# G of each batch from one-head products on 64 rows of the array, in place of products with a block matrix of the keys

**Profiler page.** One profiled execution on the slowest core, in us unless ns is written; L12 is line 12 of the kernel. 1 busy time (PEld: TensorE's weight loads), 2 busy tenths in 40 slices (PEclk: granted clock), 3 DMA queues, 4 the chain that ended last, 5 costly groups with the idle time before them and its releaser, 6 DMA issues.

```text
span 397.9 us, 8212 instructions
## 1 busy us (share of the span) xinstructions
PE 384.1 (97%) x2688; PEld 354.8 (89%) x2688; DVE 296.4 (74%) x648; ACT 311.9 (78%) x1367; POOL 288.6 (73%) x284
## 2 busy tenths in 40 slices
PE   8999999999999999999999999999999999999993
PEld 6686979999999989999999889999999889999983
DVE  6573778788687777876887687868887777787874
ACT  2465666999988748999898558998979569989982
POOL 8285169579965896689865896688955895789864
PEclk9999999999999999999999999999999999999998
DMA  6981981116460170228440170137440330322001
GB/s 208 398 283 69 337 276 74 63 67 142 111 217 34 30 283 15 65 65 202 135 153 15 53 263 14 68 108 172 129 156 2 89 119 20 122 77 79 27 15 41
DMA packets 29580, 47.71 MB, mean 120 GB/s; under 512 B 10465, under 2 KB 22626, under 8 KB 29538
## 3 DMA queue, kind: packets, MB, share of 16 engines
q1 hardware_dynamic: 28816, 46.45, 36.2%
q10 hardware_dynamic: 722, 0.74, 0.5%
HBM read 40.44 MB, written 6.74 MB: 119 GB/s over the span
## 4 chain that ended last, share of the span: by engine, by line
PE 75%; DVE 8%; ACT 7%; POOL 3%; DMA 3%; SPq 2%; issue 1%; POOLq 0%; DVEq 0%; ACTq 0%
PE bank L352 21%; PE bank L353 21%; PE bank L354 20%; PE bank L516 8%; DMA fs<-in_wv 3%; ACT attn L722 2%; PE bank L428 1%; ACT fs L753 1%; PE bank L462 1%; PE bank L380 1%; POOL xrow L1220 1%; POOL fs L1206 1%; PE bank L416 1%; SPq L307 1%; ACT kh_all L694 1%
## 5 line engine op out<-in xcount | busy, mean ns | idle before, releaser
L753 ACT ACTIVATE fs<-fs,negmax 128x77 f32<-128x77 f32 x496 | 172.4, 354 | 17.0 <-DVE negmax L990 12.5
L1206 POOL TENSOR_TENSOR fs<-fs,rsum 128x616 f32<-128x616 f32 x62 | 75.6, 1219 | 52.8 <-DVE rsum L1001 52.8
L753 ACT ACTIVATION_READ_ACCUMULATOR fs<-fs,negmax 128x1 f32 x496 | 95.7, 193 | 0.0
L1200 POOL TENSOR_TENSOR fs<-fs,rb 128x1232 f32<-128x1232 f32 x32 | 90.9, 2848 | 0.0
L352 PE MATMUL bank<-vo_hi,pt_hi 128*128 128x256 f32 x310 | 89.6, 289 | 0.0
L353 PE MATMUL bank<-vo_lo,pt_hi 128*128 128x256 f32 x310 | 86.7, 280 | 0.0
L354 PE MATMUL bank<-vo_hi,pt_lo 128*128 128x256 f32 x310 | 86.6, 280 | 0.0
L985 DVE SCALAR_TENSOR_TENSOR fs<-fs,bank 128x462 f32<-128x462 f32 (+1 forms) x96 | 55.4, 578 | 30.7 <-PE bank L354 28.5
L352 PE MATMUL bank<-g_hi,x1T_hi 128*128 128x462 f32 (+1 forms) x192 | 71.8, 374 | 0.0
L353 PE MATMUL bank<-g_lo,x1T_hi 128*128 128x462 f32 (+1 forms) x192 | 67.1, 349 | 0.0
L354 PE MATMUL bank<-g_hi,x1T_lo 128*128 128x462 f32 (+1 forms) x192 | 66.9, 348 | 0.0
(11 more groups left out here) (169 smaller groups left out, 761.5 us busy)
## 6 DMA issues: line engine op xcount, KB each, us to landing
fs<-in_fside SPq DMA_DIRECT2D x32, 616.0 KB, 4.0
xT_sb<-in_xT SPq DMA_DIRECT2D x4, 1024.0 KB, 6.7
out<-work SPq DMA_DIRECT2D x32, 128.0 KB, 1.8
rb<-rb_rows SPq DMA_DIRECT2D x4, 616.0 KB, 5.6
xrow<-in_x SPq DMA_DIRECT2D x4, 512.0 KB, 5.2
xrow<-in_x SPq DMA_DIRECT2D x4, 384.0 KB, 3.2
blk_v_hi<-vh_parts SPq DMA_DIRECT2D x8, 154.0 KB, 4.6
blk_v_lo<-vh_parts SPq DMA_DIRECT2D x8, 154.0 KB, 4.9
```

What stands on the lines that cost most here:

```text
L753: ins = nc.scalar.activation(e, e, ACT.Exp, bias=negmax[:, s % 2, h:h + 1], accum_out=sums[:, s % 2, h:h + 1])
L1200: g_.tensor_tensor(f_slot(s), f_slot(s), rb1[:, :], ALU.add).then_inc(f_biased, 1)
L1206: g_.tensor_tensor(p, p, rsum[:, s % 2, h0:h1].unsqueeze(2).broadcast_to([P, h1 - h0, KEYS]), ALU.mult).then_inc(probs_ready, 1)
```

**Old kernel.**

| what | before |
| --- | --- |
| median of 3 runs | 398.83 us (398.74 to 401.08) |
| the profiled execution's own time | 399.74 us |
| its span | 397.9 us |
| TensorE (PE) busy | 384.1 us, 97% |
| ScalarE (ACT) busy | 311.9 us, 78% |
| VectorE (DVE) busy | 296.4 us, 74% |
| GpSimd (POOL) busy | 288.6 us, 73% |
| TensorE's share of the chain that ended last | 75% |
| products of G (L428, `bank<-blk_k,wqT_sb`) | 18.1 us busy, 128 records of 128x154 |

**Computes.**

```python
x = L0(x, ctx)                                   # one head, softmax, gate, residual
qh = (x @ wq + bq).reshape(B, L, 16, 64)
kh = (ctx @ wk + bk).reshape(B, 77, 16, 64)
scores = einsum('bhqd,bhkd->bhqk', qh / 8, kh) + 2 * fside
out = softmax(scores) @ vh  ...  @ wo + bo + x   # then a layer norm
```

**Patch.** G is formed head by head. A product now takes only the 64 rows that hold one head's weights and keys, and 77 columns; the two heads of a pair stand in rows 0 to 63 and 64 to 127 and write to different banks. There are 128 such products where there were 64. `blk_k`, its copies on VectorE and its zeroing are no longer there for this purpose. A fill of a bank is four heads (308 columns) and there are eight fills for each batch in place of six (462, 462 and 308 columns, twice); they come in four groups of two, two in place of each three, and rotate over the same three banks. ScalarE and VectorE split each fill into a strided half of eight heads' columns.

```diff
...
@@ -57,6 +57,8 @@
 V_FIRST = TILES * D // AK
 WARM_UPS = 8
 L0_EARLY = 4
+G_FILLS = 4 * DC
+HALF_PAIRS = PAIRS // 2
 X1T_AFTER = {4: [0], 5: [1, 2], 6: [3], 7: [4, 5]}
 X1T_LATE = [6, 7]
 LAST = NB - 1
...
@@ -417,17 +419,23 @@
                                  m_all[:, c, bass.ds(b * KEYS, P)], start=c == 0, stop=c == DC - 1)
                 ins.then_inc(energy_filled, 1)
 
-            def g_fill(b, n, prev):
-                c, k = n // 3, n % 3
-                if c == 0 and prev:
-                    pe.wait_ge(s_biased, 3 * b * TILES - 2 + k)
-                elif c:
-                    pe.wait_ge(g_lo_ready, b * 6 + n - 2)
-                a, e = SCORE_PAIRS[k]
-                for pr in range(a, e):
-                    ins = mm(S_BANK[k][:, (pr - a) * PW:(pr - a + 1) * PW], wqT_sb[:, pr, c * P:(c + 1) * P],
-                             blk_k[:, pr * PW:(pr + 1) * PW], start=True, stop=True)
-                ins.then_inc(g_filled, 1)
+            def g_fill(b, m, prev):
+                c, u = m // 2, m % 2
+                for n in (2 * m, 2 * m + 1):
+                    if n >= 3:
+                        pe.wait_ge(g_lo_ready, b * G_FILLS + n - 2)
+                    elif prev:
+                        pe.wait_ge(s_biased, 3 * b * TILES - 2 + n)
+                    else:
+                        pe.wait_ge(*evacuated(N_SETUP - 4 + n))
+                for i in range(HALF_PAIRS):
+                    pr = u * HALF_PAIRS + i
+                    for h in range(2):
+                        rows = slice(h * DK, (h + 1) * DK)
+                        ins = mm(S_BANK[(2 * m + h) % 3][:, i * KEYS:(i + 1) * KEYS], wqT_sb[rows, pr, c * P:(c + 1) * P],
+                                 kh_all[rows, pr, bass.ds(b * KEYS, KEYS)], start=True, stop=True)
+                        if i == HALF_PAIRS - 1:
+                            ins.then_inc(g_filled, 1)
 
             def attnT(b, g):
                 pe.wait_ge(e_biased, b * GROUPS + g + 1)
...
@@ -442,7 +450,7 @@
                 if i == 1:
                     pe.wait_ge(aT_lo_ready, b * GROUPS + 2)
                 elif i in (2, 3):
-                    pe.wait_ge(g_lo_ready, b * 6 + 3 + i)
+                    pe.wait_ge(g_lo_ready, b * G_FILLS + (G_FILLS if i == 2 else G_FILLS - 2))
                 elif i >= NG:
                     pe.wait_ge(gated, b * TILES + i - NG + 1)
                 v = bass.ds(b * BANK, BANK)
...
@@ -579,15 +587,14 @@
                 if prev:
                     pT(b - 1, 6, 0)
                     pT(b - 1, 6, 1)
-                pe.wait_ge(blk_k_ready, b + 1)
-                for n in range(3):
-                    g_fill(b, n, prev)
+                g_fill(b, 0, prev)
+                g_fill(b, 1, prev)
                 if prev:
                     pT(b - 1, 6, 2)
                     pv(b - 1, 6, 0)
                 attnT(b, 0)
-                for n in range(3, 6):
-                    g_fill(b, n, prev)
+                g_fill(b, 2, prev)
+                g_fill(b, 3, prev)
                 attnT(b, 1)
                 if prev:
                     pv(b - 1, 6, 1)
...
@@ -697,10 +704,10 @@
                     ins.then_inc(su_act, 1)
 
             def g_split(b, n):
-                c, k = n // 3, n % 3
-                a, e = SCORE_COLS[k]
-                act.wait_ge(g_filled, b * 6 + n + 1)
-                copy(g_hi[:, c, a:e], S_BANK[k][:, 0:e - a]).then_inc(g_hi_ready, 1)
+                c, u, h = n // 4, n // 2 % 2, n % 2
+                hi = g_hi[:, c, u * HALF_PAIRS * PW:(u + 1) * HALF_PAIRS * PW].rearrange("p (r h n) -> p r h n", h=2, n=KEYS)[:, :, h, :]
+                act.wait_ge(g_filled, b * G_FILLS + n + 1)
+                copy(hi, S_BANK[n % 3][:, 0:HALF_PAIRS * KEYS].rearrange("p (r n) -> p r n", n=KEYS)).then_inc(g_hi_ready, 1)
 
             def vo_split(b, n):
                 act.wait_ge(vo_filled, b * VO_FILLS + n + 1)
...
@@ -793,16 +800,16 @@
                 if prev:
                     pT_split(b - 1, 6, 0)
                     pT_split(b - 1, 6, 1)
-                for n in range(3):
+                for n in range(4):
                     g_split(b, n)
                 if prev:
                     pT_split(b - 1, 6, 2)
                     ln_norm(b - 1, 5)
                 exp0(b, 1)
                 aT_split(b, 0)
-                for n in range(3, 6):
-                    if prev:
-                        exp(b - 1, 7, *EXP7_SPLIT[n - 3:n - 1])
+                for n in range(4, G_FILLS):
+                    if prev and n < 7:
+                        exp(b - 1, 7, *EXP7_SPLIT[n - 4:n - 2])
                     g_split(b, n)
                 aT_split(b, 1)
                 if prev:
...
@@ -925,13 +932,6 @@
                 v.tensor_tensor(vvs_lo[0:KEYS, n * BANK:(n + 1) * BANK], vvs_raw[n % 2],
                                 vvs_hi[0:KEYS, n * BANK:(n + 1) * BANK], ALU.subtract).then_inc(vvs_lo_ready, 1)
 
-            def blk_k_copy(b, prev):
-                if prev:
-                    dve.wait_ge(g_filled, 6 * b)
-                view = blk_k[:, :].rearrange("p (r n) -> p r n", r=PAIRS)
-                v.tensor_copy(view[0:DK, :, 0:KEYS], kh_all[0:DK, :, bass.ds(b * KEYS, KEYS)])
-                v.tensor_copy(view[DK:P, :, KEYS:PW], kh_all[DK:P, :, bass.ds(b * KEYS, KEYS)]).then_inc(blk_k_ready, 1)
-
             def energy(b, g):
                 e = attn[:, g * GROUP * P:(g + 1) * GROUP * P].rearrange("p (i n) -> p i n", i=GROUP)[:, :, 0:KEYS]
                 dve.wait_ge(energy_filled, b * GROUPS + g + 1)
...
@@ -945,10 +945,12 @@
                 v.reciprocal(rsum0[:, g * GROUP:(g + 1) * GROUP], sums0[:, g * GROUP:(g + 1) * GROUP]).then_inc(rsum0_ready, 1)
 
             def g_split(b, n):
-                c, k = n // 3, n % 3
-                a, e = SCORE_COLS[k]
-                dve.wait_ge(g_hi_ready, b * 6 + n + 1)
-                v.tensor_tensor(g_lo[:, c, a:e], S_BANK[k][:, 0:e - a], g_hi[:, c, a:e], ALU.subtract).then_inc(g_lo_ready, 1)
+                c, u, h = n // 4, n // 2 % 2, n % 2
+                lo, hi = (t[:, c, u * HALF_PAIRS * PW:(u + 1) * HALF_PAIRS * PW].rearrange("p (r h n) -> p r h n", h=2, n=KEYS)[:, :, h, :]
+                          for t in (g_lo, g_hi))
+                dve.wait_ge(g_hi_ready, b * G_FILLS + n + 1)
+                v.tensor_tensor(lo, S_BANK[n % 3][:, 0:HALF_PAIRS * KEYS].rearrange("p (r n) -> p r n", n=KEYS), hi,
+                                ALU.subtract).then_inc(g_lo_ready, 1)
 
             def aT_split(b, g):
                 dve.wait_ge(aT_hi_ready, b * GROUPS + g + 1)
...
@@ -1100,7 +1102,6 @@
                 end_norm()
 
             def head(b, prev):
-                blk_k_copy(b, prev)
                 energy(b, 0)
                 energy(b, 1)
                 if prev:
...
@@ -1317,7 +1318,6 @@
                     g_.tensor_tensor(lo[:, :, a:e], raw[:, :, a:e], hi[:, :, a:e], ALU.subtract).then_inc(w_lo_ready, 1)
             pool.wait_ge(su_filled, VVS_DONE)
             pool.wait_ge(vvs_lo_ready, NB)
-            g_.memset(blk_k[:, :], 0.0).then_inc(pads_set, 1)
             g_.memset(attn[:, :].rearrange("p (i n) -> p i n", i=TILES)[:, :, KEYS:], 0.0).then_inc(pads_set, 1)
             pool.wait_ge(wo_hi_ready, 1)
             g_.tensor_tensor(wo_lo[:, :, :].rearrange("p (c k) n -> p c (k n)", c=DC), wo_raw,
...
```

More of the change, by code:

```diff
@@ L198, in build @@
         tanh_ready, x1T_hi_ready, vo_hi_ready, pT_hi_ready, exp_done = (sem(n) for n in ("tanh_ready", "x1T_hi_ready", "vo_hi_ready", "pT_hi_ready", "exp_done"))
-        blk_k_ready, e_biased, negmax0_ready, rsum0_ready, g_lo_ready = (sem(n) for n in (
-            "blk_k_ready", "e_biased", "negmax0_ready", "rsum0_ready", "g_lo_ready"))
+        e_biased, negmax0_ready, rsum0_ready, g_lo_ready = (sem(n) for n in (
+            "e_biased", "negmax0_ready", "rsum0_ready", "g_lo_ready"))
         aT_lo_ready, gated, x1T_lo_ready, vo_lo_ready = (sem(n) for n in ("aT_lo_ready", "gated", "x1T_lo_ready", "vo_lo_ready"))
@@ L225, in build @@
         VVS_DONE = FILL_OF["vvs", NB - 1] + 1
-        N_PADS_EARLY, N_PADS = 6, 10
+        N_PADS_EARLY, N_PADS = 6, 9
         def evacuated(i):
@@ L455, in x1T @@
                 elif i == 2:
-                    pe.wait_ge(g_lo_ready, b * 6 + 4)
+                    pe.wait_ge(g_lo_ready, b * G_FILLS + G_FILLS - 1)
                 elif prev and i == 1:
@@ L491, in scores @@
                     if k == 0:
-                        pe.wait_ge(g_lo_ready, (b + 1) * 6)
+                        pe.wait_ge(g_lo_ready, (b + 1) * G_FILLS)
                         pe.wait_ge(x1T_lo_ready, b * TILES + X1T_IN_S0 + 1)
```

**Estimate beforehand.** TensorE was taken to bound the kernel, busy 384.1 of 397.9 us; head delays of 5 to 7.5 us, products' saving and later give-back counted, less some slack other engines gain, gave 404.0 us, range 399.5 to 409.0.

**Outcome.** New time over old: 1.046, so slower.

The kernel after takes 419.37 us (median of 4 runs, 414.37 to 420.39) against 399.78 us of the kernel before in the same comparison: a ratio of 1.046, 95% interval 1.042 to 1.050. It is slower by about 19.6 us, well beyond the range of the prediction.

A forecast was written before the change was run, and what follows sets the result against it.

The forecast's parts named there:

- The waits: TensorE waiting for splits in batch heads: 1.3 to 2.2 us in each of three batches, about 1 first, 5 to 7.5 altogether.
- The direction and the place: Slower, through TensorE being held up in each batch's head; chance of slower by over 1% 0.62.
- the reuse of banks: In a batch's head, the second group's fill 3 reuses fill 0's bank and waits for its split straight after the first group.
- The transposes of tile 6: In the third batch's head, behind the second group of fills, TensorE reaches them 0.3 to 0.9 us late.
- The second transposes of layer 0: Behind the last group, which waits for fill 4's split: 1.8 to 2.7 us late in the third batch, products' saving included.
- The 0.5 us to be given back later: Later waits in a batch give back about 0.5 us of the lateness after the last group of fills.
- The saving of the products: In G's groups, one-head products save at most 1.1 us a group, 2.3 a batch, if both array halves work at once.
- The way to the other side: In batch heads, halves work at once, splits come in time, most of 2.3 us kept: about 393 us; over 1% faster 0.08.

**Why the prediction was wrong, point by point.**

The main cause: the change lets eight fills of G rotate over three banks in groups of two, so that TensorE, twice in every batch, has to wait for ScalarE and VectorE to split a bank that it has only just filled. With this rotation alone, and the old products over 128 rows put back, the kernel took 416.95 us against 398.86 of the kernel before. With the 64-row products alone, in six fills over three free banks, it took 400.05 us, a ratio of 1.001 (0.999 to 1.004). So the rotation by itself costs 18.1 us, nearly as much as the 19.6 us of the whole change, if with longer waits (15.1 in place of 10.7 us, as the copies of the keys into the block matrix are back) and a higher mean clock (0.989 in place of 0.964). The waits cost twice: as long as they last, and by the falls of TensorE's clock behind them.

- *The direction and the place were right.* The prediction named the reuse of banks, and in the third batch's head its first steps came as told. The second group of fills was put 2.5 us behind the first and began 2.40 us behind it. The transposes of tile 6 after it were to be 0.3 to 0.9 us late and were 0.74 late (3.45 us after the first product of G, before 2.71). ScalarE ran 1.5 us ahead without the copies into the block matrix, as was said.
- *The clock was not in the sum.* This is the step that failed, and the largest miss. The prediction counted a wait as the time that it lasts and put what follows it at nothing. In the kernel after, the granted clock falls to 0.5 behind the waits: in the third batch 0.57 from 223.5 to 227.5 us after a wait of 1.28 us, and 0.51 from 230.5 to 234.0 after one of 1.22, and products of 256 columns that stood 0.12 us apart before stand 0.21 apart there. With five useless products put into each of the two waits of a batch, the clock stayed at 0.998 and the kernel was 11.7 us slower than before in place of 19.6: about 8 us of the loss are the clock's. In the Trainium skill, the page "TensorE: Matmul & The Clock Gate" says under "A second HAM failure mode: psum-queue depth-cycling" that a kernel cycling through PSUM banks can leave TensorE briefly idle between groups of products often enough to make its clock swing between the two levels. The traces here agree: 10.7 us of such waits after the change, and a mean clock of 0.964 where it was 0.997.
- *The waits were mis-sized.* They were to cost 1.3 to 2.2 us in each of three batches and about 1 in the first, 5 to 7.5 us in all. With the clock held up by the useless products they cost 10.1 us in the four heads, and the whole kernel was 11.7 us slower. In the last three batches the stretch from the first product of G to the first scores grew by 2.3 to 2.4 us, just above the upper figure. In the first it grew by 3.1 us, three times what was put down: there TensorE has no tile of an earlier batch to work on between the groups of fills. The second transposes of layer 0, behind the last group of fills, were to be 1.8 to 2.7 us late. In the third batch they were 2.66 us late with the useless products, as was said, but 3.91 us after the change (10.85 us after the first product of G, before 6.94), with the clock's part in it. The 0.5 us to be given back later was about right (with the useless products 2.66 us late there, 2.25 at the first scores).
- *The saving of the products was over-rated.* It was put at up to 1.1 us for eight pairs, if the two halves of the array work at once. With the 64-row products alone, eight pairs in one burst took 2.01 us in 32 records in place of 2.27 in 16. A record of 77 columns stands 0.056 us from the next ((2.01 - 0.27) / 31), where one of 154 columns stood 0.13: less than half, but far from the quarter that was hoped for. The Trainium skill ("TensorE: Matmul & The Clock Gate", "Part 3: Packing small matmuls — row/col tiling") says that products in distinct groups of rows run at the same time in the array. The trace shows only a small part of that gain with these 77 columns. What holds the records 0.056 us apart was not tested. The gain is 0.26 us for eight pairs, 0.5 a batch, and the 64-row products alone shortened the head by 0.8 us in each of the last three batches.
- *The way to the other side did not come.* The strongest way to a faster kernel, about 393 us, was that the splits come in time because ScalarE runs 1.5 us ahead. It did run ahead, but the split of the first group cannot begin before its fills are there, and the second group came straight behind them: in the third batch ScalarE began the split 1.15 us after the first product (221.52), and VectorE had other remainders to write until 222.16.

The waits sit in a loop through three engines. With TensorE's own other work moved into them the kernel took 422.03 us: its wait for G's splits fell from 10.7 to 3.1 us, but a wait of 6.4 us for GpSimd took its place, as ScalarE, in program order, could not go on to the exponentials before the later fills came.

**What to carry to other kernels.**

When a buffer is refilled, ask how long after its last fill: a refill right behind its own group puts a full round trip through the evacuating engines on TensorE's path, whatever the products cost. Price an idle stretch of TensorE with the clock that follows it: here waits that cost 10 to 12 us brought another 8 us lost to half-speed work, and useless products in the waits were worth their trouble. And before moving TensorE's work into a wait, follow the program order of the engines that it feeds, since the wait may only change its name.

**What was not expected of the hardware.**

- The granted clock falls after waits of only 1.1 to 1.3 us in a head of short bursts: with the 64-row products alone, one wait of 1.14 us in the first batch was followed by the lower level, and the other heads, without such waits, stayed at 1.00. But a wait does not always bring it, and its length alone does not decide: with the rotation alone and the old products, a wait of 2.71 us in the second batch was followed by a clock of 1.00, the same wait in the third batch by 0.61 over the next 4.4 us. In the kernel after, the first wait of the second batch, 1.28 us as in the third, left the clock at 1.00.
- The fall varies from run to run of one kernel, and the time with it: the kernel after took 414.37 us with a mean clock of 0.982, and 419.31 to 420.39 us with 0.960 to 0.964.
- 64-row products of 77 columns come every 0.056 us, and at the lower clock more slowly: 32 records took 3.33 us in a stretch that began at 47.13 (mean clock 0.57 from 47.1 to 50.4 us), where they took 2.01 at full clock.
